# Moving placings, feature parts and a softmax product from VectorE to GpSimd, and row normalisation to ScalarE

**Profiler page.** How to read it: one execution, slowest core, us unless ns; L and a number is a source line. 1 busy time by engine, 2 the same in 40 slices (tenths; PEclk the granted TensorE clock), 3 DMA queues, 4 the chain that set the end, 5 groups by cost and what they waited for, 6 DMA issues and landing times. The chain is left out here.

```text
span 3623.4 us, 97846 instructions
## 1 busy us (share of the span) xinstructions
PE 2788.4 (77%) x40120; PEld 1698.5 (47%) x40312; DVE 2575.4 (71%) x5761; ACT 1681.6 (46%) x3743; POOL 1167.2 (32%) x1608
## 2 busy tenths in 40 slices
PE   0068877588767887588874788999999999998556
PEld 0034555345654466445663333555555555553342
DVE  6559888598877888688884473777777777763442
ACT  0046655366535665366551243555555555552210
POOL 1013332233313323133320231656555555540000
PEclk6568798688877789788886799999999999999757
DMA  0101111111101111111111211000000000002000
GB/s 24 32 24 43 40 33 27 35 40 38 34 18 44 41 35 34 25 42 40 32 30 32 105 35 48 26 15 15 26 15 26 15 26 15 15 3 93 12 0 31
DMA packets 65747, 114.70 MB, mean 32 GB/s; under 512 B 21163, under 2 KB 29103, under 8 KB 61622
## 3 DMA queue, kind: packets, MB, share of 16 engines
q1 hardware_dynamic: 65270, 108.12, 10.7%
HBM read 50.48 MB, written 6.13 MB: 16 GB/s over the span
## 5 line engine op out<-in xcount | busy, mean ns | idle before, releaser
L698 POOL TENSOR_TENSOR a_x<-a_sorted,a_centre 128x240 f16<-128x240 f32 (+1 forms) x768 | 429.9, 590 | 989.9 <-PE ps L925 882.5
L925 PE MATMUL ps<-a_wnei,a_x 128*32 128x128 f16 (+1 forms) x11008 | 317.0, 268 | 83.3 <-ACT a_values L758 82.2
L758 ACT COPY a_values<-ps 128x512 f32<-128x512 f32 (+2 forms) x528 | 281.3, 574 | 207.8 <-PE ps L925 206.7
L942 PE MATMUL ps<-a_fullT,a_values 128*32 128x32 f32 (+1 forms) x11008 | 301.9, 233 | 94.6 <-DVE a_fullT L1066 94.6
L942 PEld LDWEIGHTS ps<-a_fullT,a_values 128*32 128x32 f32 (+1 forms) x11008 | 280.7, 149 | 155.0 <-DVE a_fullT L1066 106.6
L1802 POOL TENSOR_SCALAR at_pr<-at_pr,at_sum 128x544 f32<-128x544 f32 x128 | 210.6, 1645 | 333.8 <-DVE at_sum L2001 333.8
L925 PEld LDWEIGHTS ps<-a_wnei,a_x 128*32 128x32 f16 x11008 | 237.2, 107 | 127.3 <-ACT a_values L758 108.2
L775 ACT ACTIVATE a_full<-a_e,g_own 128x320 f32<-128x320 f32 (+1 forms) x576 | 266.2, 530 | 31.8 <-DVE a_e L1057 31.8
L908 PE MATMUL ps<-a_apart,a_x 128*32 128x128 f16 x5504 | 162.9, 247 | 139.3 <-DMA a_apart<-a_x 80.6
L1044 DVE TENSOR_REDUCE a_e<-ps 128x160 f32<-128x480 f32 (+1 forms) x352 | 211.8, 636 | 68.4 <-PE ps L908 67.1
L1066 DVE STREAM_TRANSPOSE a_fullT<-a_full 128x1024 f32<-128x1024 f32 x192 | 217.7, 1134 | 18.9 <-ACT a_full L775 12.5
(11 more groups left out here) (479 smaller groups left out, 7251.9 us busy)
## 6 DMA issues: line engine op xcount, KB each, us to landing
a_apart<-a_x SPq DMA_DIRECT2D x768, 64.0 KB, 2.0
g_xn<-in_ctxT SPq DMA_DIRECT2D x16, 1024.0 KB, 4.9
pl_wq<-in_wq SPq DMA_DIRECT2D x8, 1024.0 KB, 6.4
po_wo<-in_wo SPq DMA_DIRECT2D x8, 1024.0 KB
e_wb<-in_e_wb SPq DMA_DIRECT2D x2, 1024.0 KB
ca_wk<-in_wk SPq DMA_DIRECT2D x1, 2048.0 KB, 12.6
ca_wv<-in_wv SPq DMA_DIRECT2D x1, 2048.0 KB, 17.6
scratch_v_lat<-pl_vout SPq DMA_DIRECT2D x8, 256.0 KB, 2.4
```

The lines of the kernel that those rows point to most:

```text
L698: ins = pool.tensor_tensor(custom(x16, HD * U_MAX * h, [[HD, nu], [KNN, 3], [1, KNN]]), custom(window, F_COLS * h + at, [[3, nu], [1, 3], ...
L758: act.copy(w.values[:, q % 3, us[0] * cols:(us[-1] + 1) * cols], g.ps[:, 4 + i % 2, 0:len(us) * cols]).then_inc(s.vkept, 1)
L925: ins = pe.matmul(g.ps[HD * h:HD * (h + 1), 4 + i % 2, at:at + cols], w.x16[:, q % 2, h, u, :], w.wnei[l][:, part, h, :], start=(part == 0 ...
L942: ins = pe.matmul(g.ps[row:row + o, 6, at:at + HD], w.values[:, q % 3, slot * o:(slot + 1) * o], w.fullT[:, q % 2, HD * slot:HD * (slot + ...
```

**Timings so far.**

| what | value |
|---|---|
| time, median of 3 (lowest to highest) | 3623.65 us (3617.85 to 3625.61) |
| profiled execution: own time, span | 3625.22 us, 3623.4 us |
| granted TensorE clock, mean | 0.838 |
| busy over the span: PE, DVE, ACT, POOL | 2788.4, 2575.4, 1681.6, 1167.2 us |
| 300 to 400 us: PE, DVE, ACT, POOL busy; clock | 82.56, 90.57, 63.14, 35.91 us; 0.81 |
| 500 to 600 us: PE, DVE, ACT, POOL busy; clock | 76.91, 88.17, 55.79, 31.69 us; 0.91 |

**Computes.**

```python
inds_sorted = _sorted_indices(coords)             # 4 curves
inds_list = [_window_inds(s) for s in inds_sorted] # 10 neighbours
def _get_graph_features(feats, ...):
    ...
    gf = concatenate([center, neigh - center], -1)  # per curve
    ...
    x16 = x.astype(float16).astype(float32)
    scores = einsum('bihd,bjhd->bhij', qh, qh) / sqrt(headdim)
    attn = softmax(scores, axis=-1)
    out = einsum('bhij,bjhd->bihd', attn, qh)
    return out @ W_lin.T + b_lin
def _instance_norm(x, axes): return (x - mean) / sqrt(var + 1e-05)
def _lrelu(x): return where(x > 0, x, 0.2 * x)
g1 = _get_graph_features(feats, ...)
feats1 = _lrelu(_instance_norm(conv1(g1))).max(-1)
g2 = _get_graph_features(feats1, ...)
feats2 = _lrelu(_instance_norm(conv2(g2))).max(-1)
return _lrelu(_instance_norm(conv3(concat(feats, feats1, feats2))))
```

**Modification.** The placings, the splitting into parts (which now reads the input features directly, without a copy) and the multiplication of the exponentials by the inverse sums go to GpSimd. Normalisation of the features and of the output rows becomes one activation with scale and offset on ScalarE; GpSimd makes the offset; VectorE keeps the leaky step. In layer 1 the two halves' maxima are one reduction.

```diff
+            def normalise(q):            # gpsimd
+                n = slots(q)
+                e = w.e[:, q % 2, 0:n, :]
+                pool.wait_ge(s.inverted, q + 1)
+                pool.tensor_tensor(e, e, w.rsum[:, q % 2, 0:n, None].broadcast_to([P, n, KNN]),
+                                   ALU.mult).then_inc(s.normed, 1)
+
+            def split(r):                # gpsimd
+                if made(r) > 1:
+                    pool.wait_ge(s.gathered, made(r) - 1)
+                if layer(r):
+                    pool.wait_ge(s.turned, r % NS + 1)
+                    src = w.fn[:, r % 2]
+                else:
+                    at = ((it * NS + group(r)) & (LAT - 1)) * C_IN
+                    src = g.xnT[:, :, bass.ds(at, C_IN)]
+                for p in range(3):
+                    ins = pool.tensor_copy(w.parts[:, p], src)
...
+                    link(pool.tensor_tensor(w.rest[:, :, :], src, w.parts[:, p], ALU.subtract))
+                    src = w.rest[:, :, :]
...
                 differences(step + 2)
                 if k == 4 and done is not None:
+                    l = layer(done)
                     pool.wait_ge(s.var, variances(done))
-                    pool.tensor_tensor(w.rstd[:, :], w.var[:, :], w.half[:, :], ALU.pow).then_inc(s.rstd, 1)
+                    link(pool.tensor_tensor(w.rstd[:, :], w.var[:, :], w.half[:, :], ALU.pow))
+                    pool.tensor_scalar(w.offset[:, :], w.bias[:, l:l + 1], w.meanb[:, 0:1], w.rstd[:, 0:1],
+                                       ALU.subtract, ALU.mult).then_inc(s.rstd, 1)
...
+                if step >= NQ:
+                    continue
+                normalise(step)
+                if k == 0:
+                    split(r + 1)
+                    if layer(r):
+                        pool.wait_ge(s.gathered, r)
+                        pool.wait_ge(s.ranked, UNITS * ((r - NS) // 2 + 1))
+                for x, i in places(r, k):
+                    place(pool, g, w, s, x, i)
...
+            def normalise_features(r):   # scalar
+                l = layer(r)
+                act.wait_ge(s.rstd, variances(r))
+                f = w.f[:, 0:2, :] if l else w.feat1[:, r % NS:r % NS + 1, :]
+                act.activation(f, w.peak[:, r % 2, 0:l + 1, 0:P], ACT.Identity, bias=w.offset[:, 0:1],
+                               scale=w.rstd[:, 0:1]).then_inc(s.linear, 1)
+
+            def finish_rows(r):          # scalar
+                act.wait_ge(s.rstd, variances(r) + 1)
...
+                act.activation(w.o32[:, :], g.ps[0:32, 7, :], ACT.Identity, bias=w.offset3[:, 0:1],
+                               scale=w.r3[:, 0:1]).then_inc(s.linear3, 1)
...
-            def normalise(q):            # vector
+            def invert_sums(q):
                 n = slots(q)
                 e = w.e[:, q % 2, 0:n, :]
                 dve.wait_ge(s.exped, q + 1)
                 link(dve.tensor_reduce(w.rsum[:, q % 2, 0:n], e, AX.X, ALU.add))
-                link(dve.reciprocal(w.rsum[:, q % 2, 0:n], w.rsum[:, q % 2, 0:n]))
-                dve.tensor_tensor(e, e, w.rsum[:, q % 2, 0:n, None].broadcast_to([P, n, KNN]),
-                                  ALU.mult).then_inc(s.normed, 1)
+                dve.reciprocal(w.rsum[:, q % 2, 0:n], w.rsum[:, q % 2, 0:n]).then_inc(s.inverted, 1)
...
-                for half in range(l + 1):
-                    if not l:
-                        link(dve.bn_stats(w.stats[:, r % 2, k, :], w.h[:, half, 0:valid(k)]))
-                    link(dve.tensor_reduce(w.peak[:, r % 2, half, 3 * U_MAX * k:3 * (U_MAX * k + nu)],
-                                           w.h[:, half, 0:nu * BLK].rearrange("p (n j) -> p n j", j=KNN), AX.X, ALU.max))
+                if not l:
+                    link(dve.bn_stats(w.stats[:, r % 2, k, :], w.h[:, 0, 0:valid(k)]))
+                link(dve.tensor_reduce(w.peak[:, r % 2, 0:l + 1, 3 * U_MAX * k:3 * (U_MAX * k + nu)],
+                                       w.h[:, 0:l + 1, 0:nu * BLK].rearrange("p a (n j) -> p a n j", j=KNN), AX.X, ALU.max))
...
             for step in range(steps):    # vector
                 r, k, done = at_step(step)
                 if step < NQ:
                     shift(step)
+                if done is not None and k == 5:
+                    leak_features(done)
+                if k == 0 and r >= 2 and layer(r - 2):
+                    leak_rows(r - 2)
...
                 if step < NQ:
-                    normalise(step)
+                    invert_sums(step)
                     if k == 0:
                         keep_centre_term(r)
-                        if not layer(r + 1):
-                            features(r + 1)
-                        split(r + 1)
...
-                    for x, i in places(r, k):
-                        place(dve, g, w, s, x, i)
```

**Estimate beforehand.** The prediction took a graph step to be mostly VectorE's queue, TensorE close behind. Of 235 us gain, 130 us would show, less 36 us for GpSimd's fuller steps: about 95 us faster, 3,530 us, range 3,445 to 3,625 us.

**Outcome.** Run time went up by 0.59%.

| kernel | median, us | lowest to highest | runs |
|---|---|---|---|
| before | 3624.63 | 3616.01 to 3630.66 | 6 |
| with the change | 3645.45 | 3638.33 to 3650.56 | 6 |

The change makes the kernel slower by 0.6%: ratio 1.0059, 95% interval 1.0039 to 1.0078. The profiled execution took 3648.63 us (span 3646.6 us). The granted clock over the whole execution was no lower: 0.854 there and 0.838 in the profiled execution before.

What follows compares the result with a forecast made beforehand.

Steps and rivals of the forecast that it cites:

- The subtraction of 128x320 that stood for it in the forecast: VectorE in the graph rows: 0.91 us beside GpSimd's differences, 0.49 us without; a busier GpSimd should slow VectorE some 50 us.
- the remaining gain: VectorE work saved after GpSimd's slowing, 235 us; half to show in 36 of 48 steps and at starts of runs, 130 us.
- The named way to the other side: GpSimd's placings delay differences, regrouping transfers and next scores, remaining gain disappears under TensorE: near 3,665 us; slower 0.14.

**Why the prediction was wrong.**

The prediction said 3,530 us, faster by 95; the kernel took 3645.45 us, slower by 21 (ratio 1.0059, 1.0039 to 1.0078). The main cause, shown by changing the order alone: GpSimd works off its queue in order, and in each step (a batch of points; six steps make a run, eight runs a pass) the change put the softmax product, which waits for VectorE's sums, ahead of the feature parts (three bf16 parts of the features), the placings (permutation matrices made by comparison) and the next neighbour differences. At the start of the third run of the first pass GpSimd idled 2.92 us for the sums and only then made the parts, which needed nothing but input features and which TensorE's gather waited for. With the same operations on the same engines and only the parts and placings issued ahead of the product, the kernel took 3569.01 us, 76 us less than the changed kernel and 56 us less than the kernel before. The parts alone ahead gave 3583.16 us, so 62 of the 76 us go with them.

- VectorE was to give up near 285 us, less 50 us by which a busier GpSimd slows it: 235 us. This was right in the main: VectorE was busy 267.5 us less. (Placings and products had been counted to 1800 us only; 256 placings and 192 products moved in all.) What stayed on VectorE took some 31 us more in the graph passes, by the sum over operations of the same shape and number. The subtraction of 128x320 that stood for it in the forecast has only 7 us of that: 545 ns in the mean of 160 before, 590 ns after. With the product last the sum was some 50 us, and with placings and product back on VectorE 7 us. The traces agree in kind with a lock: before the change one such subtraction took 0.91 us beside GpSimd's differences and another 0.49 us without them. The Trainium skill, SBUF — State Buffer, section "SBUF: two separate sides", says that GpSimd and VectorE share one pair of ports, as a lock, and that a VectorE operation with two SBUF inputs needs it against a GpSimd operation that reads SBUF.
- In the first two runs of a pass, with three placings a step, GpSimd was to need 7.7 us a step against 6.8 us for such a step before, plus 36 us in all. A placing took 1,600 ns, near the 1.55 us of the forecast, and where GpSimd's queue ran without a gap a step took 7.8 us. These runs lost 9.9 us a pass, 40 in all, so the number came out, but by luck. The 6.8 us was too short: the twelve steps of these two runs had taken 90.6 us a pass, 7.55 us each. GpSimd's work there was 91.5 us a pass, so the load alone exceeds the time there was by 0.9 us a pass, 4 us in all. The rest is waiting: 9.0 us a pass for VectorE's sums, in a queue with no slack. With the same work in the better order, parts and placings ahead of the product, the waiting for the sums was 0.4 us a pass and these runs lost 2.6 us a pass; with only the parts ahead they lost 6.1.
- "In the other steps GpSimd needs 3 to 6.2 us, which fits." This is the step that failed, and with it the gain that was to show there. Busy time was held against the length of a step, as if GpSimd could use any gap. It waited 407.0 us for VectorE's sums in the graph passes, with work behind the wait that others needed. In the third and fourth run of a pass, which have no placings and where GpSimd was busy for half of the time, the parts behind the product kept TensorE's gather waiting, and the two runs grew from 84.9 to 87.2 us a pass; with the parts ahead they took 82.6.
- About half of the remaining gain was to show, 130 us, outside the first two runs. The other six runs of a pass showed 6.1 us, 24 in all. With only the parts ahead of the product the trace shows 18.5 us a pass in these runs, 74 in all, and with the placings ahead too 22.3 and 89, in an execution that was some 20 us faster than its median. So half was too much even without the wait. That TensorE binds soon was expected (VectorE was 8 to 11 points fuller by the two rows of the page before, not 6 to 11). One place where other engines bind is the fifth step of the third run, where TensorE and ScalarE pass six rank comparisons to and fro; before and after the change:

```profile
370.47 5.50 PE L464 MATMUL ps<-a_rk 4*128 4x512 bf16 x12
...
380.88 5.50 PE L464 MATMUL ps<-a_rk 4*128 4x512 bf16 x12
```

  That step took 8.4 us before and 8.9 after, in the mean. How much of the missing gain lies in such places was not tried.
- Not in the forecast: the drain at the end of a pass, from its last exponential to the next pass's first, grew from 48.0 to 51.9 us, 12 us over the three between passes, and stayed at 52.3 us with placings and product back on VectorE. So a part comes with what was still moved there, the row normalisation's hand-overs among it. With the parts ahead of the product it was 50.0 us, and with the placings ahead too 49.8, so another part hangs on the order. In the changed kernel's timeline at the end of the first pass:

```profile
651.03 0.16 DVE L1168 TENSOR_SCALAR a_var<-ps 128x1 f32<-128x1 f32 x1 [1.11 <-PE ps L1015]
...
651.52 0.57 POOL L755 TENSOR_TENSOR a_rstd<-a_var,a_half 128x1 f32<-128x1 f32 x1 [10.46 <-DVE a_meanb L1170]
652.21 0.39 POOL L756 TENSOR_SCALAR a_offset<-a_bias,a_meanb,a_rstd 128x1 f32<-128x1 f32 x1
652.63 0.60 ACT L852 ACTIVATE a_f<-a_peak,a_offset,a_rstd 128x256 f32<-128x256 f32 x1 [5.96 <-POOL a_offset L756]
653.26 0.43 DVE L1190 SCALAR_TENSOR_TENSOR a_f<-a_f 128x256 f32<-128x256 f32 x1 [1.82 <-ACT a_f L852]
```

  and before:

```profile
644.48 0.16 DVE L1126 TENSOR_SCALAR a_var<-ps 128x1 f32<-128x1 f32 x1 [1.10 <-PE ps L952]
...
645.90 0.42 DVE L1139 SCALAR_TENSOR_TENSOR a_f<-a_f 128x256 f32<-128x256 f32 x1
```

  From the variance to the features it takes 2.66 us through three engines; before, 1.84 us. The output rows add 0.6 us in the same way. What makes the rest of the 4 us was not tried.

The named way to the other side was that the placings delay differences, transfers and scores while the rest of the gain disappears under TensorE, at 3,665 us; being slower had been given a chance of 0.14. It is what happened in part: in the first two runs of a pass the delay is in the traces. But the parts, which it did not name, carry most of the loss, and the rest of the gain did not disappear under TensorE: the better order brought 74 to 89 us of it back without taking any work off TensorE. What it missed is that this hung on the order of one queue.

What the two big moves are worth at all: with placings and product left on VectorE, and only parts, row normalisation and maxima moved, the kernel took 3568.43 us; with them on GpSimd in the better order 3569.01 us. The two moves gain nothing here. The 54 us against the kernel before come from the parts, the row normalisation and the maxima; which of the three was not separated.

**What to carry to other kernels.**

When work is moved to an engine with room, write its queue for one step out in order and mark which instruction waits for whom: what stands behind a wait inherits it, however idle the engine is by its busy share. Put what needs nothing new, and what others wait for, ahead of what waits, here the feature parts and the placings ahead of the softmax product (76 us, with no change in the work). And if taking away either of two moved parts helps as much as taking away the other (3582 us with the placings back on VectorE, and with the product back), suspect the queue that they share before their costs.

**What the runs showed of the hardware.**

A comparison with a per-row factor, which has one tensor as input, is dear on GpSimd: 512 elements a partition took 1,600 ns, 3.1 ns an element, against 429 ns on VectorE, 3.7 times. A product of two tensors of 320 elements took 748 ns in the mean, 2.3 ns an element, against 542 ns on VectorE, 1.4 times. The Trainium skill, GPSIMD Engine Reference, section 3.1 "Elementwise — side-by-side cycle accounting", has about 2.6 cycles an element on GpSimd against 1 on VectorE, and gives the 2.6 for operations with two inputs. That is a count of cycles, which no run here shows; in time the two-input product came out nearer to VectorE than the one-input comparison.

A busy GpSimd can hold up a small instruction of VectorE for long. A scaling of 128x2 elements (the pivot) took 168 to 171 ns in all 16 cases before, and 192 to 1,899 ns with the change. In the three longest, 1,892 to 1,899 ns, it began beside GpSimd's differences and ended some 0.02 us behind the last of them. With placings and product back on VectorE it took 168 to 170 ns again.
